# The queries' softmax of the last attention as 16 biased exponentials per unit

### What does this kernel compute?

```python
q = x @ Wq                                  # x: (32, 112, 256), q: (32, 112, 512)
k, v = jnp.split(context @ Wkv, 2, axis=-1)
q = layer_norm(q, ln_q_g, ln_q_b)
q, k, v = (split(q), split(k), split(v))    # 8 heads of 64
...
q = jax.nn.softmax(q, axis=-1) * SCALE      # over the 64 columns of a head
k = jax.nn.softmax(k, axis=2)
ctx = jnp.einsum('bhnd,bhne->bhde', k, v)   # (64 x 64) per head
out = jnp.einsum('bhnd,bhde->bhne', q, ctx) # heads side by side afterwards
out = layer_norm(out, ln_out_g, ln_out_b)
x = x + out @ Wout                          # x is layer-normalised before this block
```

### Which lines change?

The largest value of each head is taken negated (`low`), and ScalarE adds it as a per-partition bias in the exponential, one exponential for each of 2 sequences x 8 heads. VectorE's subtraction goes. The sum is taken one step later and first in VectorE's list, the statistics of the four norms are gathered in one batch per step (all `bn_stats`, one wait, all `bn_aggr`, one wait), GpSimd's scaling moves to lag 4, and its affine now waits until the exponentials have read `qa`.

```diff
@@ -2425,7 +2425,7 @@
         xT = sb("xT", [P, DC, N2])
         q1 = sb("q1", [S, 2, HD])
         qa = sb("qa", [S, 2, HD])
-        qmx = sb("qmx", [S, 2, H])
+        low = sb("low", [S, 2, H])
         qs = sb("qs", [S, 2, HD])
         qr = sb("qr", [S, 2, H])
         qn = sb("qn", [S, 2, HD])
@@ -2441,7 +2441,7 @@
 
         weights, cx_zero = sem("weights"), sem("cx_zero")
         cx_ready = [sem(f"cx_ready{i}") for i in range(2)]
-        names = ("xn_done t_done xT_done q_done shift_done q1_done on_done qg_done qa_done qmx_done qsub_done qexp_done qsum_done "
+        names = ("xn_done t_done xT_done q_done shift_done q1_done on_done qg_done qa_done low_done qexp_done qsum_done "
                  "qn_done o_done y_ps_done y_done h_done part_done biased")
         m = {x: sem(x) for x in names.split()}
         tq_done, qT_done, to_done, oT_done = (sem(x) for x in ("tq_done", "qT_done", "to_done", "oT_done"))
@@ -2494,29 +2494,35 @@
             ch.link(V.memset(ns.mv[:], 1.0))
             ch.link(V.memset(last.part[:], 0.0))
 
-            def stats(column, src, s_in, lag):
-                def fn(k, p):
-                    ch.begin()
-                    if s_in is not None:
-                        got(k, p, dve, s_in)
-                    if n(k, p) + lag > 0:
-                        dve.wait_ge(m["shift_done"], n(k, p) + lag)
+            queries_of = lambda p, b: ps_q[b][0:S, :]
+            outputs_of = lambda p, b: ps_o[b][0:S, :]
+            row_of = lambda p, b: rows.x[:, 2 * p + b]
+
+            def norms(step):
+
+                ch.begin()
+                columns = []
+                for s, lag, column, src in ((None, 0, 4, row_of), ("y_done", 7, 6, row_of), ("o_done", 5, 2, outputs_of),
+                                            ("q_done", 2, 0, queries_of)):
+                    p = step - lag
+                    if not 0 <= p < UN:
+                        continue
+                    if s is not None:
+                        dve.wait_ge(m[s], p + 1)
                     for b in range(2):
                         end = V.bn_stats(ns.st[:, column + b], src(p, b))
-                    ch.link(end)
-                    for b in range(2):
-                        end = V.bn_aggr(ns.mv[:, column + b], ns.st[:, column + b])
-                    ch.link(end)
-                return fn
-
-            def norms(step):
-
-                ch.begin()
+                        columns.append(column + b)
+                ch.link(end)
+                for column in columns:
+                    end = V.bn_aggr(ns.mv[:, column], ns.st[:, column])
+                ch.link(end)
                 for s, back in (("xn_done", 1), ("q1_done", 3), ("on_done", 6), ("h_done", 8)):
                     if step >= back:
                         dve.wait_ge(m[s], min(step - back + 1, UN))
                 ns.finish(ch)
                 V.scalar_tensor_tensor(shift[:], ns.mv[:, :, 0], -1.0, ns.rs[:], ALU.mult, ALU.mult).then_inc(m["shift_done"], 1)
+                if step + 1 < UN + 7:
+                    dve.wait_ge(m["shift_done"], step + 1)
 
             def opening(k, p):
                 norms(n(k, p))
@@ -2531,13 +2537,10 @@
                 V.tensor_reduce(last.part[0:S, p:p + 1], last.h[:, 2 * p:2 * p + 2].rearrange("s b n -> s (b n)"), AX.X, ALU.max,
                                 apply_absolute_value=True).then_inc(m["part_done"], 1)
 
-            def q_shift(k, p):
+            def q_low(k, p):
                 got(k, p, dve, "qa_done")
-                V.tensor_reduce(qmx[:].rearrange("s b h -> s (b h)"), heads(qa), AX.X, ALU.max).then_inc(m["qmx_done"], 1)
-                got(k, p, dve, "qmx_done")
-                after(k, p, dve, m["qn_done"])
-                V.tensor_tensor(heads(qs), heads(qa), qmx[:].rearrange("s b h -> s (b h)").unsqueeze(2).to_broadcast([S, 2 * H, DH]),
-                                ALU.subtract).then_inc(m["qsub_done"], 1)
+                after(k, p, dve, m["qexp_done"])
+                V.tensor_reduce(low[:].rearrange("s b h -> s (b h)"), heads(qa), AX.X, ALU.max, negate=True).then_inc(m["low_done"], 1)
 
             def q_sum(k, p):
                 ch.begin()
@@ -2551,12 +2554,7 @@
                 x = rows.x[:, 2 * p:2 * p + 2]
                 V.tensor_tensor(x, ps_y[0:S, :].rearrange("s (b n) -> s b n", b=2), x, ALU.add).then_inc(m["y_done"], 1)
 
-            queries_of = lambda p, b: ps_q[b][0:S, :]
-            outputs_of = lambda p, b: ps_o[b][0:S, :]
-            row_of = lambda p, b: rows.x[:, 2 * p + b]
-            pipeline(dve, UN, [(stats(4, row_of, None, 0), 0), (stats(6, row_of, "y_done", 7), 7), (stats(2, outputs_of, "o_done", 5), 5),
-                               (stats(0, queries_of, "q_done", 2), 2), (opening, 0), (closing, 7), (q_shift, 3), (largest, 8),
-                               (residual, 6), (q_sum, 3)], UN)
+            pipeline(dve, UN, [(q_sum, 4), (opening, 0), (closing, 7), (q_low, 3), (largest, 8), (residual, 6)], UN)
             dve.wait_ge(m["part_done"], UN)
 
         @block.tensor
@@ -2657,8 +2655,13 @@
                 end.then_inc(m["on_done"], 1)
 
             def q_exp(k, p):
-                got(k, p, act, "qsub_done")
-                A(qs[:], qs[:], ACT.Exp).then_inc(m["qexp_done"], 1)
+                got(k, p, act, "low_done")
+                after(k, p, act, m["qn_done"])
+                for b in range(2):
+                    for h in range(H):
+                        r = slice(DH * h, DH * (h + 1))
+                        end = A(qs[:, b, r], qa[:, b, r], ACT.Exp, bias=low[:, b, h:h + 1])
+                end.then_inc(m["qexp_done"], 1)
 
             def copy_q(b):
                 def fn(k, p):
@@ -2687,7 +2690,7 @@
 
             def q_affine(k, p):
                 got(k, p, g, "q1_done")
-                after(k, p, g, m["qsub_done"])
+                after(k, p, g, m["qexp_done"])
                 nc.gpsimd.tensor_tensor(qa[:], q1[:], each(qg), ALU.mult).then_inc(m["qg_done"], 1)
                 got(k, p, g, "qg_done")
                 nc.gpsimd.tensor_tensor(qa[:], qa[:], each(qbias), ALU.add).then_inc(m["qa_done"], 1)
@@ -2703,7 +2706,7 @@
                 x = rows.x[:, 2 * p:2 * p + 2]
                 nc.gpsimd.tensor_tensor(x, x, last.bias[:], ALU.add).then_inc(m["biased"], 1)
 
-            pipeline(g, UN, [(q_scaled, 3), (q_affine, 2), (biased, 8)], UN)
+            pipeline(g, UN, [(q_scaled, 4), (q_affine, 2), (biased, 8)], UN)
             g.wait_ge(m["biased"], UN)
 
 
```

### Where does the old version spend its time?

How to read it: one execution, slowest core, us unless ns; L and a number is a source line. 1 busy time by engine, 2 the same in 40 slices (tenths; PEclk the granted TensorE clock), 3 DMA queues, 4 the chain that set the end, 5 groups by cost and what they waited for, 6 DMA issues and landing times. The chain is left out here.

```text
span 2992.4 us, 47092 instructions
## 1 busy us (share of the span) xinstructions
PE 2487.3 (83%) x15892; PEld 1808.3 (60%) x15892; DVE 1767.3 (59%) x4181; ACT 1334.7 (45%) x3308; POOL 838.1 (28%) x777
## 2 busy tenths in 40 slices
PE   4777599999996998798999999797787887547874
PEld 3555356666664776567989999564455555325553
DVE  5666668888885887430000000243699989767884
ACT  2222167777774445332222222132466666536553
POOL 1000056666663444510000000340112121133443
PEclk9999799999997999899999999799899999778875
DMA  3000000101003201611212112430000000010001
GB/s 73 1 0 0 28 30 29 32 28 32 28 23 102 109 29 49 180 44 32 66 59 66 61 62 65 114 85 27 22 15 21 15 21 9 4 42 15 18 11 50
DMA packets 134918, 126.86 MB, mean 42 GB/s; under 512 B 44416, under 2 KB 126151, under 8 KB 133880
## 3 DMA queue, kind: packets, MB, share of 16 engines
q1 hardware_dynamic: 120632, 103.99, 11.7%
q0 software_dynamic: 5760, 12.87, 1.4%
q10 hardware_dynamic: 8384, 8.24, 0.9%
HBM read 82.26 MB, written 40.95 MB: 41 GB/s over the span
## 5 line engine op out<-in xcount | busy, mean ns | idle before, releaser
L1792 DVE COPY ex_y<-ex_ps_y 112x512 f32<-112x512 f32 x40 | 27.7, 692 | 518.5 <-PE ex_ps_y L1759 518.5
L1759 PE MATMUL ex_ps_y<-moe_w,ex_hT 128*112 128x256 f32 x1280 | 282.9, 379 | 0.0
L844 ACT ACTIVATE ca_es<-ca_scores,ca_nm 125x112 f32<-125x112 f32 x1024 | 257.3, 402 | 36.1 <-DVE ca_nm L703 36.1
L1781 ACT ACTIVATE ex_hT<-ex_ps_h 128x448 f32<-128x448 f32 x160 | 86.9, 543 | 407.4 <-PE ex_ps_h L1749 407.4
L1759 PEld LDWEIGHTS ex_ps_y<-moe_w,ex_hT 128*112 128x112 f32 x1280 | 223.3, 177 | 46.7
L1749 PE MATMUL ex_ps_h<-ex_xT,moe_w 128*128 128x224 f32 x1280 | 250.5, 354 | 1.1 <-ACT ex_xT L1773 1.1
L1749 PEld LDWEIGHTS ex_ps_h<-ex_xT,moe_w 128*128 128x128 f32 x1280 | 243.5, 191 | 4.4 <-ACT ex_xT L1773 1.5
L1823 POOL DMA_INDIRECT co_rows<-expert_out,moe_batch_slots x64 | 63.3, 989 | 637.7 <-issue 637.7
L703 DVE TENSOR_REDUCE ca_nm<-ca_scores 125x8 f32<-125x896 f32 x192 | 198.8, 1076 | 59.3 <-PE ca_scores L792 59.1
L905 POOL TENSOR_TENSOR ca_folded<-ca_es 125x896 f32<-125x896 f32 x96 | 200.1, 2084 | 37.7 <-ACT ca_es L844 31.4
L792 PE MATMUL ca_scores<-ca_qm,ca_kT 64*125 64x448 f32 x768 | 180.6, 574 | 4.3 <-ACT ca_es L844 2.1
(11 more groups left out here) (469 smaller groups left out, 5855.5 us busy)
## 6 DMA issues: line engine op xcount, KB each, us to landing
moe_w<-L_ffn_moe_w SPq DMA_DIRECT2D x16, 1024.0 KB, 18.1
ca_ct<-ctx SPq DMA_DIRECT2D x32, 375.0 KB
expert_in<-ma_zeros SPq DMA_DIRECT2D x7, 1280.0 KB
ex_xr<-expert_in SPq DMA_DIRECT2D x40, 224.0 KB, 2.9
expert_out<-ex_y SPq DMA_DIRECT2D x40, 224.0 KB, 2.3
ck_ct<-ctx ACTq DMA_DIRECT2D x16, 375.0 KB
ck_ct<-ctx SPq DMA_DIRECT2D x16, 375.0 KB
lc_cx<-context_by_head SPq DMA_DIRECT2D x64, 64.0 KB
```

Source lines behind the costliest of these rows:

```text
L844: last = nc.scalar.activation(es[:, t, a * S:(a + 1) * S], ps_s[0:TN, 2 * i + h // 4, h % 4 * S:(h % 4 + 1) * S], ACT.Exp, bias=nm[:, t, a ...
L1759: last = nc.tensor.matmul(ps_y[p % 2][0:S, b * D:(b + 1) * D], hT[:, p % 2, f, b * S:(b + 1) * S], w2s[:, p // PER, f], start=f == 0, stop ...
L1781: nc.scalar.activation(hT[:, p % 2, 2 * h:2 * h + 2].rearrange("p f n -> p (f n)"), ps_h[h][:, 0:2 * R2], ACT.Gelu).then_inc(g_done[h], 1)
```

### How fast was the old version?

| | |
|---|---|
| time, median of 3 runs | 2996.66 us (2993.74 to 2999.67) |
| profiled execution: time, span | 2994.26 us, 2992.4 us |
| TensorE, VectorE, ScalarE, GpSimd busy in the span | 83%, 59%, 45%, 28% |
| the stage: first and last subtraction of VectorE | 2655.5 and 2898.9 us |
| the stage: end, where the next one starts | about 2942 us |
| 2802 to 2834 us: TensorE, VectorE, ScalarE, GpSimd busy | 25.4, 26.2, 18.3, 15.6 of 32.0 us |

### What was expected?

TensorE's fixed order plus two round trips to ScalarE was taken to bound full steps, staying at 17.05 us; filling and draining steps give back some 3 us, so 2996.7 - 3 = about 2994 us, range 2984 to 3005.

### What happened to the run time?

Run time stayed within half a per cent, up by 0.36%.

| | before | after |
|---|---|---|
| median of 7 runs, us | 2999.67 | 3009.20 (3003.35 to 3017.32) |
| ratio after / before | | 1.0036, 95% interval 1.0021 to 1.0050 |
| span of the profiled execution, us | 2992.4 | 3015.6 |
| the stage: from the clearing of its context tile to the first operation behind it | 2621.06 to 2942.20 = 321.1 | 2630.95 to 2965.42 = 334.5 |
| from the first to the last unit's softmax (15 steps) | 2655.49 to 2898.86 = 243.4 | 2663.77 to 2922.24 = 258.5 |

The kernel became slower by 0.36%, some 10 us, and its median of 3009.20 us lies above the forecast range, which ended at 3005 us.

The account below looks back on a forecast made before the run.

Parts of the forecast that it names:

- what bounded the full steps before: Full steps of the stage: TensorE's fixed order plus two round trips to ScalarE set 17.05 us, which would stay.
- VectorE's 1.8 us of idle time: Before the residual addition, VectorE idles up to 1.8 us each step waiting for TensorE's output projection, so it isn't the limit.
- the price of the exponentials: On ScalarE: sixteen biased exponentials at 0.18 to 0.25 us each, 3 to 4 us per unit, 2 to 3 more than before.
- ScalarE's 5.0 us of idle time: ScalarE's idle time per step before the first copy between transposes, claimed to hold the exponentials' added 2 to 3 us.
- the first transpose of queries has about 1 us to spare: On TensorE: GpSimd's query scaling, later behind the affine, was claimed to stay covered by about 1 us of slack.
- filling and draining give back 3 us: Steps that fill and drain the stage, where VectorE is nearer the limit: 0.2 to 0.5 us less each, some 3 us.
- the way to the slower side: Loop over VectorE and ScalarE, exponentials to query normalisation and back: about 17.8 us per step, 3005 us; slower had chance 0.19.

### Why was the prediction wrong?

**The main cause.** The kernel became 0.36% slower because the sixteen exponentials stand in a loop that now runs once per step through GpSimd: only when they are done may GpSimd overwrite the single query tile with the next unit's queries (gain and bias, 4.7 us, then the last layer's bias, 1.27 us), and only behind these does it scale the queries whose exponentials are done (1.90 us), for which TensorE's transposes, ScalarE's copies and then the next query norm and exponentials wait. Exponentials, GpSimd's start, its four operations, transposes with copies, and the two norms come to 3.93 + 0.14 + 7.88 + 2.84 + 2.65 = 17.44 us, and 17.84 us where the transposes and copies took 3.2 us, against the 17.05 us that TensorE's own order takes. With a second buffer for that tile, all sixteen exponentials kept, the kernel took 2990.49 us, 0.18% less than the kernel before. With one exponential of 1.07 us in place of the sixteen and the single buffer kept it took 2992.88 us, 0.16% less. Either cut is enough, so the loss is the loop and neither the exponentials' load nor the new order alone. In the early steps, which are half of the loss, a second loop lies close behind: exponentials, sum, statistics, norm and query norm over VectorE and ScalarE, 15.8 us there, with one VectorE operation stretched to 1.7 us beside a GpSimd operation, against 16.5 us of the loop through GpSimd and 14.5 us of a step before. With a second buffer the stretch went as well, so how much of the early loss would have stayed with the GpSimd loop alone cut is not shown.

**Right: what bounded the full steps before.** That TensorE with two round trips to ScalarE set 17.05 us, and that VectorE's 1.8 us of idle time meant no gain there from a lighter VectorE, held. With a second buffer, or with one exponential in place of the sixteen, the full steps return to 17.06 to 17.07 us and not below it.

**Right: the price of the exponentials.** Forecast were 3 to 4 us per unit, and they took 3.93 us (0.245 us each). ScalarE's 5.0 us of idle time did hold the addition: with all sixteen exponentials and two buffers the full step is 17.06 us.

**Wrong, the step that failed: "the first transpose of queries has about 1 us to spare".** The forecast saw that the scaling queues behind the affine (gain and bias) and the affine behind the exponentials, and left it there as covered. In the trace the scaled queries came 2.2 us after TensorE was ready for them (2811.75 for 2809.59 us). The end of the exponentials, the four GpSimd operations behind them and the way back to the next exponentials should have been added up as a loop, like the one over VectorE: the durations were all in the trace of before but for the 3.93 us, and the sum is over 17.05 us. Rows of the kernel before, which the forecast didn't add up:

```profile
2798.62 1.06 ACT L2661 ACTIVATE lc_qs<-lc_qs 112x1024 f32<-112x1024 f32 x1
...
2804.73 2.36 POOL L2691 TENSOR_TENSOR lc_qa<-lc_q,lc_qg 112x1024 f32<-112x1024 f32 x1
...
2807.17 2.35 POOL L2693 TENSOR_TENSOR lc_qa<-lc_qa,lc_qbias 112x1024 f32<-112x1024 f32 x1
...
2808.64 0.55 PE L2588 MATMUL lc_ps_t<-ident,lc_qn 112*128 112x112 f32 x4
...
2809.48 1.26 POOL L2704 TENSOR_TENSOR rows_b_x<-rows_b_x,ip_bias 112x512 f32<-112x512 f32 x1
```

An estimate from them: exponentials from 2798.62 us on, 3.93 us long, then GpSimd's 2.36 + 2.35 + 1.26 us and its scaling of 1.90 us end at 2810.4 us, 1.8 us behind the transposes' start at 2808.64 and not 1 us ahead of it.

**Wrong: filling and draining give back 3 us.** The early steps became longer, 15.5, 16.5, 16.3 us for 14.2, 14.5, 14.5, because the same loop, there without the 1.27 us of the last bias, is over 16 us, where a step before took about 14.5 us. About half of the added 15 us lies in the first six of the fifteen steps (7.5 us, by the distance of the norm's results). With two buffers for the query tile they do come down, to 11.7, 13.0, 14.3, 15.3 and 15.1 us for 13.8, 14.2, 14.5, 14.5 and 15.8 before the change, and that is where the 0.18% of this kernel comes from (its stage is 6.5 us shorter than before): the forecast's gain was there, behind a wait it had not priced.

**Half right: the way to the slower side.** The forecast's rival, a loop of exponentials, sum, statistics, norm and query norm, gave 17.8 us per step and 3005 us. Time and step came out near that (3009.20 us, 17.4 to 17.9 us), but by luck and over another engine (the forecast took 0.28 us an exponential, and with the 0.245 us measured its own sum is 17.2 us): this loop measures 16.84 us in the full steps of the changed kernel, below the limit of 17.05. It became the binding one in the full steps only with GpSimd's old order put back, at 18.16 us per step and 3012.88 us.

### What carries over to other kernels?

When an operation that releases a single buffer gets longer, walk from its end through everything that waits for the release, on every engine, until the same operation of the next round: if the sum is over the present step, the idle time of the engine that got the extra work is no protection. In-order queues belong in that walk: an operation queued behind the waiting one (here the scaling behind the affine) waits too, though it needs nothing from it. Here the second buffer took the changed kernel from 3009.20 to 2990.49 us, where the kernel before took 2996.86 us with neither; the second buffer without the change was not measured.

### What did the runs show of the hardware?

- A bias from a tile makes a short ScalarE operation dearer. Sixteen exponentials of 112x64 took 3.93 us with a per-partition bias (0.245 us each) and 2.44 us without (0.152 us each; these also worked in place). The Trainium skill's page "ScalarE: Activation LUTs", section "What ACT_TABLE_LOAD costs", gives 280 ns with a pointer bias, some 93 ns less without, 0.833 ns per column, and an overlap of about 93 ns back to back. An estimate from these figures for 64 columns is 0.240 and 0.147 us. The traces agree, with 0.245 and 0.152 us.
- VectorE operations on 8 columns of 0.17 us each lasted 1.82 us in the changed kernel and up to 2.37 us with GpSimd's order put back, each ending within 0.1 us of a GpSimd operation that ran when they began; with GpSimd idle at that place (two buffers) the same operation took 0.17 us. The kernel before had such stretches too, 0.75 and 1.18 us in each full step. All of them are TENSOR_SCALAR; the statistics and the sums (TENSOR_REDUCE, 1.22 us beside GpSimd and without it) were not stretched in the steps shown. The Trainium skill's page "SBUF — State Buffer", section "Who interferes with whom", says that a VectorE instruction in a two-port mode and a GpSimd instruction contend for a shared pair of ports, which the one issued first holds for its whole length, that `tensor_scalar` can enter such a mode, and that `tensor_reduce` on trn2 can't. The traces of these kernels agree as far as they go; they don't show the mode of an instruction.
- TensorE's granted clock, a mean of its two levels, 2.4 and 1.2 GHz, was 0.79 of full speed from 2737 to 2769 us in both kernels. In the early steps, from 2660 to 2737 us, it was 0.87 before and 0.73 in the changed kernel; with one exponential it was 0.79 there and the kernel no slower than before, so a lower clock alone doesn't make the loss. In the changed kernel the full steps of 17.8 us had 0.79 to 0.80 and those of 17.4 us 0.86 to 0.90, with four transposes of queries at 1.01 and 0.60 us: the clock carries up to 0.4 us of such a step, and 17.4 us at the higher clock is over the 17.05 us of before all the same.
